# A fused mixture-of-experts layer on one core: the first token group ahead of the router, and the router in column tiles

## The chip, the cores and the metric

The kernel runs on one core of a Trainium2 chip. Its five engines run side by side, each with a queue of its own that is worked off in order: TensorE (matrix products, results in PSUM banks), VectorE, ScalarE, POOL (GpSimd) and SyncE (SP), which here issues most transfers. They meet only at semaphores. The metric is the device time of one execution in microseconds; lower is better.

## The reference

The input is x, 8 x 512 tokens of 512 values (T = 4096, H = 512). The output is x plus a layer of eight experts, two for each token, and a shared expert:

```python
logits = (x @ wt.T + repeat(g @ wg.T, s)) / 2
scores = softmax(logits); topk_w, topk_idx = top_k(scores, 2)
topk_w = topk_w / (topk_w.sum(-1) + 1e-20)
y_all[e] = (leaky(x @ w_gate[e]) * (x @ w_up[e])) @ w_down[e]      # 512 -> 256 -> 512
y = sum over k of y_all[topk_idx_k] * topk_w_k
p = (leaky(x @ sw_gate) * (x @ sw_up)) @ sw_down                    # 512 -> 512 -> 512
out = x + y + p
```

## The kernel before

**Arithmetic.** x and the gate, up and expert weights are each split into a high and a low f16 part after a scaling by a power of two, and a product is three passes (high x high, low x high, high x low). The scale comes from the sum of squares of the tensor: ScalarE or VectorE squares it with an accumulated sum, POOL adds over the partitions, VectorE makes the power (`power`, line 783). ScalarE writes the high part (`high`, line 596), VectorE the low part (`chunk_low`, line 795). The weights come in 19 chunks: SG, SU, SD (shared gate, up, down) and gu(e), dn(e) for each expert. An expert's chunk is loaded twice: once to be measured (`measure`, line 592), once to be split.

**Tokens.** They go in eight groups of 512. Four stages follow each other:

1. *Router stage* (lines 363 to 379, 620 to 634, 816 to 843, 1131 to 1147). For each group, in the order 1, 2, ..., 7, 0 (`order`), TensorE makes four f32 products of 8 x 512 logits, accumulated in one bank, and, one group later, four transposes (`logits_tr`). VectorE adds the bias and copies (line 835), VectorE or ScalarE squares the group. Group 0 is last, then the scale of all of x follows (`x_scale`), and x of group 0 is split (`x_high`, `x_low`).
2. *Early groups* 0, 1 and 2 of the shared expert (`EARLY` = 3; lines 666 to 695, 986 to 1022, 1196 to 1211). A group has four parts m, numbered s = 4g + m. For each, TensorE runs `gate_up` (24 products), ScalarE `shared_gate`, VectorE the two operations of `shared_h` (lines 965, 967), ScalarE `h_high` and VectorE line 971. Then TensorE runs `down` (48 products in four banks), and ScalarE copies the rows out (`rows_out`, which adds to p_ok). Between the parts ScalarE and VectorE measure and split the expert weights. Which chunk follows which part is written out by hand in the tables MEASURE_A, MEASURE_B, MEASURE_DOWN, HIGH_..., LOW_... (lines 54 to 62). VectorE also does the routing there: first and second choice ahead of and behind part 0, counts, positions, `tiles_of_experts` and `slots` behind group 0, `hot_tiles` and `hot_rows` in parts 4 and 5, `tile_scales` behind group 1. TensorE computes the map from slots to tokens (`slot_map`, 64 products) inside `down(1)`, into the bank of ps_g[1].
3. *Expert tiles*: 71 tiles of 128 slots. POOL gathers rows of x, ScalarE and VectorE split them, SP turns them with transposing transfers, TensorE multiplies. POOL may start once the map is there (`map_ok`), the first two gathers behind the split of gu(3), the third behind that of dn(5), since the rows land where these chunks were staged. TensorE's first tile waits for the splits of all experts but the last.
4. *Late groups* 3 to 7 of the shared expert, with the combining of the experts' rows.

x of groups 1 and 2 is loaded a second time for stage 2 (`load_x`, line 358). The constant field iota_t (128 x 4096 f16) for `hot_tiles` and `hot_rows` is written by ScalarE (line 683).

Of the kernel before, what the change touches and what calls it, by code (L numbers as in the profile page):

```python
# [59 lines left out]
LOW_A = [[], [SD], [], [], [], [], [], [], [], [], [], []]  # L60
LOW_B = [[], [], [], [], [], [], [gu(0), dn(0)], [gu(1)], [dn(3), gu(4)], [dn(4), gu(5)], [dn(5), gu(6)], [dn(6)]]
LOW_DOWN = [[], [dn(1), gu(2), dn(2), gu(3)], []]

BEHIND_MEASURED = {gu(0): gu(5), dn(0): dn(5), gu(1): gu(7), dn(1): dn(7)}
BEHIND_SPLIT = {dn(2): dn(0), gu(3): gu(1), dn(3): dn(1), gu(4): gu(2), dn(4): dn(2), dn(5): dn(3), gu(6): gu(4),
                dn(6): dn(4)}
LAST_E = NE - 1
PIECES = KH + KM

# [5 lines left out]
C_ID, C_TRI, C_IOTA, C_REV, C_SCAN, C_TOK, C_W = 0, 128, 256, 384, 392, 648, 680  # L75


def moe_kernel(nc, x, xT, wtT, wgT, condT, w_gate, w_up, w_down, sw_gate, sw_up, sw_down, consts, out):
# [7 lines left out]
    with ctx:  # L86
# [45 lines left out]
        wt_sb = sb("wt_sb", [P, KH, NE])  # L132
        wg_sb = sb("wg_sb", [G, NE])
        cond_sb = sb("cond_sb", [G, NG])
        bias_sb = sb("bias_sb", [NE, NG])
# [10 lines left out]
        squares = sb("squares", [P, CHUNKS + 1])  # L146
        sq_all = sb("sq_all", [P, CHUNKS + 1])
        half_exp = sb("half_exp", [P, CHUNKS + 1], I32)
        scale = sb("scale", [P, CHUNKS + 1])
        inv = sb("inv", [P, CHUNKS + 1])  # L150
        x_squares = sb("x_squares", [P, NG])
        inv_sh = sb("inv_sh", [P, 2])
# [7 lines left out]
        X = CHUNKS  # L160
# [12 lines left out]
        lt = gs_t[0:NE, :].rearrange("p (b t) -> p b t", b=2)  # L173
# [19 lines left out]
        def stage(n):  # L193
# [37 lines left out]
        dump = [scr[:, k * 1024:(k + 1) * 1024].bitcast(BF16) for k in range(2)]  # L231
# [5 lines left out]
        hot1, hot2, rank, tmp = s3(4), s3(5), s3(6), s3(7)  # L237
        cnt_ec = scr[:, 2048:2304].rearrange("p (e c) -> p e c", e=NE)
# [11 lines left out]
        ps_lt, ps_bias, ps_log, ps_rank, ps_cnt, ps_map = bank[6:8], bank[4], bank[5], bank[7], bank[6], bank[1]  # L250
# [9 lines left out]
        bias_mm, bias_ok = sem("bias_mm"), sem("bias_ok")  # L260
# [5 lines left out]
        counts_ok, rows_ok, map_mm, map_ok = sem("counts_ok"), sem("rows_ok"), sem("map_mm"), sem("map_ok")  # L266
        xsq_act, xsq_dve, xsum_ok, xall_ok, xscale_ok = sem("xsq_act"), sem("xsq_dve"), sem("xsum_ok"), sem("xall_ok"), sem("xscale_ok")
# [21 lines left out]
        order = list(range(1, NG)) + [0]  # L289

# [36 lines left out]
        def _(sp):  # L327
            def load_chunk(n):
                if n in BEHIND_MEASURED:
                    sp.wait_ge(sq_ok, BEHIND_MEASURED[n])  # L330
                if n in BEHIND_SPLIT:
                    sp.wait_ge(hi_ok, split_count(BEHIND_SPLIT[n]))
                    sp.wait_ge(lo_ok, split_count(BEHIND_SPLIT[n]))
# [30 lines left out]
            for j, g in enumerate(order):  # L364
# [10 lines left out]
                if j == 1:  # L375
                    load_chunk(SG)
# [938 lines left out]
```

## Time and profile before

| | us |
|---|---|
| ordinary runs | 604.45, 616.32 (median), 1547.25 |
| profiled execution | 610.01 |
| its span, first to last instruction | 608.2 |
| TensorE busy | 582.2 (96%) |
| VectorE busy | 414.1 (68%) |
| ScalarE busy | 320.5 (53%) |
| POOL busy | 194.1 (32%) |

Busy time is from the page of the profiled execution. Shares over the whole span hide that the stages have different limits; the rows below are of the first 165 us, where the code of the change runs. A row of a timeline gives start and duration in us, engine, line, operation, tiles and count; the brackets at its end tell how long the engine had been idle, and what ended that.

### The profile page before, as it was taken

What the parts mean: (1) busy time and instruction counts of PE and PEld (TensorE: products, weight loads), DVE (VectorE), ACT (ScalarE), POOL (GpSimd) and SP (SyncE); (2) the same over time, 40 slices, a digit from 0 to 9 for tenths busy, and PEclk for the clock granted to TensorE, in tenths of its full rate; (3) what the DMA queues carried; (4) which work ended last, traced back from release to release, by engine and by line L of the source; (5) the groups of instructions that cost most, each with busy time, mean ns of one, the idle gap of its engine ahead of it and who ended that gap; (6) DMA issues with size and microseconds to landing.
All of it is one profiled execution on the core that took longest, in us unless ns stands there. A gap on an engine that the chain in (4) does not pass through costs nothing.

```text
span 608.2 us, 9649 instructions
## 1 busy us (share of the span) xinstructions
PE 582.2 (96%) x2594; PEld 289.0 (48%) x2594; DVE 414.1 (68%) x899; ACT 320.5 (53%) x607; POOL 194.1 (32%) x259
## 2 busy tenths in 40 slices
PE   6899999899799999999979999999999999999997
PEld 1124645746344443444434444444445556464646
DVE  2488579898576666676655676666626869696655
ACT  2646986566476666776656566666532222222220
POOL 0000000022432233322433543343108858685400
PEclk9899999799999999999999999999999999999999
DMA  8939887373899999999999999999748696969431
GB/s 282 402 140 363 289 301 249 131 246 120 168 202 282 236 270 231 257 225 296 231 211 234 269 246 268 241 247 240 189 145 288 202 337 198 343 196 344 157 108 70
DMA packets 175681, 143.76 MB, mean 236 GB/s; under 512 B 119888, under 2 KB 136272, under 8 KB 175632
## 3 DMA queue, kind: packets, MB, share of 16 engines
q1 hardware_dynamic: 164832, 107.75, 67.5%
q0 software_dynamic: 10800, 35.40, 20.4%
q8 instruction: 26, 0.43, 0.3%
q14 instruction: 23, 0.19, 0.1%
HBM read 88.19 MB, written 27.00 MB: 189 GB/s over the span
## 4 chain that ended last, share of the span: by engine, by line
PE 53%; DMA 12%; DVE 11%; ACT 7%; issue 6%; SPq 6%; POOL 4%; DVEq 0%; POOLq 0%; ACTq 0%
PE bank L1224 17%; PE bank L1160 14%; PE bank L1177 8%; PE bank L1238 8%; PE bank L1139 4%; POOL wexp L553 3%; DMA htx<-in_xT 3%; SPq L400 2%; DMA area<-gs_t 2%; ACT wexp L594 2%; SPq L405 1%; PE bank L1190 1%; DVE htx L1032 1%; DMA htx<-xrow 1%; DMA area<-in_x,idx_e 1%
## 5 line engine op out<-in xcount | busy, mean ns | idle before, releaser
L1238 PE MATMUL bank<-wexp,area 128*128 x426 | 103.3, 379 | 5.8 <-DMA area<-gs_t 5.5
L1160 PE MATMUL bank<-htx,swgu 128*128 128x512 f16 x480 | 104.6, 379 | 0.0
L1224 PE MATMUL bank<-wexp,xb 128*128 x432 | 99.2, 379 | 2.4 <-DVE htx L1032 1.3
L1224 PE MATMUL bank<-wexp,htx 128*128 x420 | 97.8, 383 | 2.5 <-DMA htx<-xrow 2.4
L553 POOL DMA_INDIRECT wexp<-slot_rows,idx_c x64 | 69.8, 1091 | 15.2 <-issue 11.6
L514 POOL DMA_INDIRECT area<-in_x,idx_e x71 | 70.8, 997 | 11.3 <-POOL idx_e L510 8.2
L1160 PEld LDWEIGHTS bank<-htx,swgu 128*128 128x128 f16 x480 | 46.6, 98 | 56.7 <-issue 1.0
L1238 PEld LDWEIGHTS bank<-wexp,area 128*128 128x128 f16 x426 | 41.1, 98 | 57.8 <-issue 9.2
L1224 PEld LDWEIGHTS bank<-wexp,xb 128*128 128x128 f16 x432 | 41.9, 98 | 54.5 <-issue 4.8
L510 POOL COPY idx_e<-slot_tok 128x1 int32<-128x1 int32 x71 | 19.6, 276 | 151.0 <-DVE xb L979 65.8
L1224 PEld LDWEIGHTS bank<-wexp,htx 128*128 128x128 f16 x420 | 41.2, 99 | 53.8 <-issue 6.4
L1049 DVE SCALAR_TENSOR_TENSOR gs_t<-htx,h_scale,gs_t 128x256 f16<-128x256 f32 x71 | 35.5, 500 | 43.0 <-ACT gs_t L711 27.8
L1160 PE MATMUL bank<-xb,swgu 128*128 128x512 f16 x288 | 63.2, 379 | 1.5 <-DVE gs_t L967 1.1
L1177 PE MATMUL bank<-swd,ht_late 128*128 128x512 f32 x240 | 56.6, 394 | 0.1
L651 ACT ACTIVATE gs_t<-bank,inv_sh 128x512 f32<-128x512 f32 x32 | 21.8, 683 | 65.8 <-PE bank L1160 54.2
L1028 DVE SCALAR_TENSOR_TENSOR gs_t<-gs_t 128x256 f32<-128x256 f32 x71 | 34.1, 481 | 27.5 <-ACT gs_t L701 25.5
L705 ACT ACTIVATE gs_t<-htx 128x256 f32<-128x256 f32 x71 | 29.6, 417 | 42.3 <-DVE htx L1032 37.2
L1177 PEld LDWEIGHTS bank<-swd,ht_late 128*128 128x128 f32 x240 | 45.0, 188 | 10.3 <-DVE ht_late L971 0.5
L701 ACT ACTIVATE gs_t<-bank,inv_gu 128x256 f32<-128x256 f32 x71 | 33.3, 468 | 28.5 <-PE bank L1224 26.6
L718 ACT ACTIVATE area<-bank,y_scale 128x512 f32<-128x512 f32 x71 | 47.5, 669 | 1.1 <-PE bank L1238 1.1
L1160 PEld LDWEIGHTS bank<-xb,swgu 128*128 128x128 f16 x288 | 27.7, 98 | 35.9 <-DVE gs_t L967 2.1
L711 ACT ACTIVATE gs_t<-htx,h_scale 128x256 f16<-128x256 f32 x71 | 35.5, 500 | 15.0 <-DMA area<-gs_t 9.9
(158 smaller groups left out, 724.0 us busy)
## 6 DMA issues: line engine op xcount, KB each, us to landing
slot_rows<-area SPq DMA_DIRECT2D x71, 256.0 KB
htx<-in_xT SPq DMA_DIRECT2D x6, 1024.0 KB, 9.3
area<-in_x SPq DMA_DIRECT2D x20, 256.0 KB
out_dram<-area SPq DMA_DIRECT2D x20, 256.0 KB
wexp<-in_w_gate SPq DMA_DIRECT2D x9, 512.0 KB, 4.4
wexp<-in_w_up SPq DMA_DIRECT2D x9, 512.0 KB, 5.4
area<-in_w_down SPq DMA_DIRECT2D x9, 512.0 KB, 4.8
wexp<-in_xT SPq DMA_DIRECT2D x4, 1024.0 KB, 14.0
```

What stands on the lines that cost most here:

```text
L514: nc.gpsimd.indirect_dma_start(out=xg[i % R], out_offset=None, in_=x, in_offset=bass.IndirectOffsetOnAxis(ap=idx_e[:, b:b + 1], axis=0)).t ...
L553: nc.gpsimd.indirect_dma_start(out=yg[:, b, k, :], out_offset=None, in_=slot_rows, in_offset=bass.IndirectOffsetOnAxis(ap=idx_c[:, n:n + 1 ...
L701: A(ge[:, b % 2, :], ps_gu[b][:, 0:M], C, scale=inv_gu[:, bass.ds(i, 1)]).then_inc(eg_ok, 1)
L705: A(ge[:, b % 2, :], he[:, b % 2, :], ACT.Square, accum_out=h_sq[:, b:b + 1]).then_inc(hsq_ok, 1)
L711: A(hrow[:, b % 2, 0, :], he[:, b % 2, :], C, scale=h_scale[:, b:b + 1]).then_inc(ehhi_ok, 1)
L718: A(ysb[:, i % R, :], ps_y[b][:, :], C, scale=y_scale[:, b:b + 1]).then_inc(ey_ok, 1)
L1028: V.scalar_tensor_tensor(g, g, SLOPE, g, ALU.mult, ALU.max).then_inc(elg_ok, 1)
L1049: V.scalar_tensor_tensor(hrow[:, b % 2, 1, :], h, h_scale[:, c], hrow[:, b % 2, 0, :], ALU.mult, ALU.subtract).then_inc(ehlo_ok, 1)
L1160: last = mm(ps[b][:, :], swgu[:, which, wp, k, m * P:(m + 1) * P], xhl[:, xp, k, :], start=n == 0, stop=n == 3 * KH - 1)
L1177: last = mm(ps_p[t][:, :], ht[:, hp, m, t * P:(t + 1) * P], swd[:, wp, m, :], start=m == 0 and n == 0, stop=m == KS - 1 and n == 2)
L1224: last = mm(ps_gu[b][:, :], xts[b][:, xp * KH + k, :], w, start=n == 0, stop=n == 3 * KH - 1)
L1238: last = mm(ps_y[b][:, :], hts[:, b, hp * KM + m, :], w, start=n == 0, stop=n == 3 * KM - 1)
```

## The change

- **Order of the head.** Group 0 and the shared gate and up weights are loaded first; groups 1 to 7 follow in order. Group 0 has a scale of its own, X0, made from its own squares; the other groups keep the scale X of all of x.
- **Router.** The four products of a group no longer accumulate in one bank region: each goes to a column tile of its own (32 columns at partitions 32k, with wt padded from 8 to 32 columns). The turn of the logits is now a product with a 128 x 8 selection matrix (0.5 where the row modulo 32 is the expert), which sums the four tiles. The bias is one product with a matrix of ones and is added by VectorE in `first_choice`.
- **Where the routers stand.** TensorE: routers 0, 1, 2 and two turns, then the first gate-up (`first_gate_up`, with its low-weight passes last), routers 3 to 5, part 1, routers 6 and 7, part 2. The choices of the routing move to parts 2 and 3, counts and positions behind group 0, tiles and slots behind part 4, `hot_tiles` to parts 5 and 6, `hot_rows` to part 7, `tile_scales` to part 9.
- **x is kept** for groups 0, 1 and 2 (`x_home`), `load_x` is gone.
- **The slot map** moves from `down(1)` to the place ahead of part 9 in group 2, and into bank 7, one of the banks of `down`; it waits for `p_ok` at 8.
- **iota_t** and tok_h are written by POOL, ahead of the sum for X.
- The tables of chunks are rewritten: measurements start in part 2, the splits of gu(0) and dn(0) move to part 7, each later chunk mostly a part later.

```diff
-MEASURE_A = [[gu(0)], [], [gu(2)], [gu(3)], [], [gu(7)], [], [], [], [], [], []]
-MEASURE_B = [[dn(0)], [gu(1), dn(1)], [dn(2)], [], [dn(6)], [dn(7)], [], [], [], [], [], []]
-MEASURE_DOWN = [[dn(3), gu(4), dn(4), gu(5), dn(5)], [], []]
-HIGH_A = [[], [SD], [], [], [], [], [dn(0)], [dn(1)], [gu(4)], [], [dn(5)], [dn(6)]]
-HIGH_B = [[], [], [], [], [], [gu(0)], [gu(1)], [gu(2)], [dn(4)], [gu(5)], [gu(6)], []]
-HIGH_DOWN = [[], [dn(2), gu(3), dn(3)], []]
+MEASURE_A = [[], [], [gu(0)], [dn(1)], [dn(3)], [dn(4)], [dn(5)], [gu(7)], [], [], [], []]
+MEASURE_B = [[], [], [dn(0), gu(1)], [gu(2)], [gu(4)], [gu(5)], [gu(6), dn(6)], [dn(7)], [], [], [], []]
+MEASURE_DOWN = [[dn(2), gu(3)], [], []]
+HIGH_A = [[], [], [], [], [], [], [], [], [dn(2)], [dn(3)], [dn(4)], [dn(5)]]
+HIGH_B = [[], [SD], [], [], [], [], [], [gu(0), dn(0)], [gu(3)], [gu(4)], [gu(5)], [gu(6), dn(6)]]
+HIGH_DOWN = [[], [gu(1), dn(1), gu(2)], []]
+LOW_B = [[], [SD], [], [], [], [], [], [gu(0), dn(0)], [dn(2), gu(3)], [dn(3), gu(4)], [dn(4), gu(5)], [dn(5), gu(6), dn(6)]]
+LOW_DOWN = [[], [gu(1), dn(1), gu(2)], []]
...
+            for k in range(KH):
+                sp.dma_start(x_router(0)[:, k * GT:(k + 1) * GT], xT_v[:, k, 0:GT]).then_inc(x1_in[k], 16)
+            load_chunk(SG)
+            load_chunk(SU)
+            for g in range(1, NG):
+                sp.dma_start(x_router(g).rearrange("p (k t) -> p k t", k=KH), xT_v[:, :, g * GT:(g + 1) * GT]
...
+            pool.wait_ge(cst_in, 48)
+            nc.gpsimd.tensor_copy(tok_h[:, :], cst[:, C_TOK:C_TOK + NC])
+            nc.gpsimd.tensor_copy(iota_t, cst[:, C_IOTA:C_IOTA + P].unsqueeze(2).to_broadcast([P, P, NC])).then_inc(iota_ok, 1)
             pool.wait_ge(xsum_ok, 1)
...
+            square(SG)
+            x_high(0)
+            square(SU)
+            high(SG)
+            high(SU)
...
+            square_x(0)
+            dve.wait_ge(x0all_ok, 1)
+            power(sq_all[:, X0:X0 + 1], half_exp[:, X0:X0 + 1], scale[:, X0:X0 + 1], inv[:, X0:X0 + 1]).then_inc(x0scale_ok, 1)
+            chunk_scale(SG)
+            x_low(0)
+            logits_out(0)
+            chunk_scale(SU)
...
+                    last = mm(ps_lt[g % 2][k * COLS:(k + 1) * COLS, :], wt_sb[:, k, :], x_router(g)[:, k * GT:(k + 1) * GT],
+                              start=True, stop=True, tile_position=(0, k * COLS))
...
+                    last = mm(ps_log[:, c * NE:(c + 1) * NE], lt[:, g % 2, t * P:(t + 1) * P], cst[:, C_SEL:C_SEL + NE],
+                              start=True, stop=True)
...
-                pe.wait_ge(h_ok, 2 * KS)
+                pe.wait_ge(p_ok, 2 * TPG)
...
+            router(0)
+            router(1)
+            logits_tr(0)
+            router(2)
+            logits_tr(1)
+            first_gate_up()
+            for g in range(3, 6):
+                router(g)
+                logits_tr(g - 1)
+            bias_sums()
+            gate_up(1, 1, 0, first=True)
+            router(6)
+            logits_tr(5)
+            router(7)
+            logits_tr(6)
+            logits_tr(7)
             for g in range(EARLY):
                 for m in range(KS):
                     s = g * KS + m
+                    if s == KS + 1:
+                        pe.wait_ge(counts_ok, 1)
                     if s == 2 * KS + 1:
-                        pe.wait_ge(map_ok, 1)
-                    gate_up(s, m, g, first=s < 2)
...
+                        slot_map()
+                    if s >= 2:
+                        gate_up(s, m, g)
```

## Rows read from the trace of the kernel before

**Rows 1.** Timeline, ScalarE, then TensorE: start, duration, engine, line, operation, count

```profile
49.51 0.69 ACT L651 ACTIVATE gs_t<-bank,inv_sh 128x512 f32<-128x512 f32 x1 [1.84 <-PE bank L1160]
...
76.79 10.53 PE L1160 MATMUL bank<-xb,swgu 128*128 128x512 f16 x48
...
109.97 8.91 PE L1190 MATMUL bank<-wexp 128*128 128x71 f16 x64 [1.88 <-DVE gs_t L967]
118.62 5.32 PE L1177 MATMUL bank<-swd,ht_early 128*128 128x512 f32 x12
...
156.83 5.57 PE L1224 MATMUL bank<-wexp,xb 128*128 x24 [1.01 <-DMA xb<-xb]
...
164.84 6.90 PE L1224 MATMUL bank<-wexp,htx 128*128 x24 [2.44 <-DMA htx<-xrow]
```

**Rows 2.** Busy time by stretch: stretch, length, PE, PEld, DVE, ACT, POOL busy, clock, DMA

```profile
0.00:44.10 44.10, 35.88 (x98) 8.16 (x98) 21.42 (x32) 19.59 (x21) 1.37 (x7) 0.96 0.75 272
...
82.00:123.80 41.80, 38.50 (x186) 25.94 (x185) 35.06 (x45) 27.05 (x34) 1.86 (x3) 0.88 0.66 223
123.80:156.80 33.00, 32.02 (x145) 18.33 (x144) 27.19 (x28) 20.04 (x26) 9.84 (x10) 1.00 0.55 172
```

**Rows 3.** Timeline of the head, the router products of two groups

```profile
18.01 5.19 PE L1139 MATMUL bank<-htx,wt_sb 128*8 128x512 f32 x8 [2.28 <-DMA htx<-in_xT]
...
23.47 3.60 PE L1139 MATMUL bank<-wexp,wt_sb 128*8 128x512 f32 x8
```

**Rows 4.** Timeline of the head, first reads of the first group and of sw_gate

```profile
7.06 2.29 DVE L824 SCALAR_TENSOR_TENSOR wexp<-xb 128x2048 bf16<-128x2048 f32 x1 [7.06 <-DMA xb<-in_xT]
...
15.41 1.91 ACT L590 ACTIVATE swgu<-acc 128x2048 bf16<-128x2048 f32 x1 [1.24 <-DMA acc<-in_sw_gate]
```

**Rows 5.** Weight loads by shape, 0 to 157 us: busy us, mean ns | idle before

```profile
L1177 PEld LDWEIGHTS bank<-swd,ht_early 128*128 128x128 f32 x144 | 28.5, 200 | 8.2 <-DVE ht_early L971 1.4
...
L1127 PEld LDWEIGHTS bank<-cst,gs_t 8*128 8x128 f32 x32 | 2.6, 136 | 6.6 <-issue 6.0 <-DVE gs_t L835 0.6
```

**Rows 6.** VectorE by shape, 0 to 157 us

```profile
L967 DVE SCALAR_TENSOR_TENSOR gs_t<-bank,inv_sh,gs_t 128x512 f32<-128x512 f32 x12 | 9.0, 751 | 0.4
L801 DVE SCALAR_TENSOR_TENSOR wexp<-area,scale,wexp 128x1024 f16<-128x1024 f32 x7 | 9.0, 1280 | 0.0
L971 DVE TENSOR_TENSOR ht_early<-gs_t,ht_early 128x512 fp32r<-128x512 f32 x12 | 8.3, 692 | 8.2 <-ACT ht_early L655 8.2
...
L801 DVE SCALAR_TENSOR_TENSOR wexp<-wexp,scale 128x2048 f16<-128x2048 f32 x3 | 7.0, 2347 | 0.0
...
L951 DVE TENSOR_TENSOR wexp<-wexp,row_h 128x2272 f16<-128x2272 f16 x2 | 2.7, 1334 | 0.0
...
L941 DVE TENSOR_TENSOR area<-tile_cmp,inv 128x568 f32<-128x568 f32 x2 | 1.6, 778 | 0.1
```

**Rows 7.** ScalarE by shape, 0 to 157 us

```profile
L609 ACT ACTIVATE wexp<-area,scale 128x1024 f16<-128x1024 f32 x7 | 8.0, 1138 | 0.0
L645 ACT ACTIVATE xb<-acc,scale 128x512 f16<-128x512 f32 x12 | 7.7, 712 | 6.4 <-DVE inv_sh L814 6.4
...
L618 ACT ACTIVATE acc<-bank 128x512 f32<-128x512 f32 x12 | 6.5, 592 | 1.7 <-PE bank L1177 1.4
...
L609 ACT ACTIVATE wexp<-wexp,scale 128x2048 f16<-128x2048 f32 x3 | 6.0, 1995 | 0.0
...
L683 ACT ACTIVATE wexp<-cst 128x4096 f16<-128x4096 f32 x1 | 3.6, 3617 | 0.0
```

**Rows 8.** POOL by shape, the whole span

```profile
L507 POOL TENSOR_TENSOR acc<-acc,htx 128x512 f32<-128x512 f32 x12 | 15.6, 1297 | 66.3 <-DMA htx<-in_x 58.5 <-issue 7.7
```

**Rows 9.** Timeline, VectorE, tiles and slots of the routing: the first and last row

```profile
78.23 0.17 DVE L905 TENSOR_SCALAR wexp<-wexp 128x8 f32<-128x8 f32 x1
...
84.72 0.19 DVE L929 CAST tile_exp<-tile_f 1x71 int32<-1x71 f32 x1
```

**Rows 10.** Timeline, SP's queue: the first two transposing transfers of the expert tiles

```profile
153.86 2.72 SPq L400 DMA_TRANSPOSE xb<-xb  x2
```

More of the change, by code:

```diff
@@ L675, in _ @@
                         high(n)
+                    if s == 0:
+                        square_x(3)
                     h_high(s, m, ht_early)
+                    if s == 0:
+                        square_x(5)
+                        square_x(6)
+                    if s == 1:
+                        square_x(7)
                     if m == KS - 1 and g + 1 < EARLY:
@@ new lines, in x_scale, with square_x @@
+                V.tensor_scalar(inv_sh[:, 1, :], inv[:, SG:SU + 1], inv[:, X:X + 1], None, ALU.mult).then_inc(xscale_ok, 1)
+            def square_x(g):
+                if g:
+                    dve.wait_ge(xt_in[g], 16)
+                    dve.wait_ge(xsq_dve, ON_DVE.index(g))
+                else:
+                    for k in range(KH):
+                        dve.wait_ge(x1_in[k], 16)
+                V.scalar_tensor_tensor(dump[1], x_router(g), 1.0, x_router(g), ALU.mult, ALU.mult,
+                                       accum_out=x_squares[:, g:g + 1]).then_inc(xsq_dve, 1)
@@ L1117, in _, with router @@
             mm = nc.tensor.matmul
-            ident = cst[:, C_ID:C_ID + P]
             PASSES = ((0, 0), (0, 1), (1, 0))
             pe.wait_ge(wt_in, 16)
-            def logits_tr(j):
-                pe.wait_ge(lt_ok, j + 1)
+            def router(g):
+                if g:
+                    pe.wait_ge(xt_in[g], 16)
+                if g >= 2:
+                    pe.wait_ge(lt_ok, g - 1)
+                for k in range(KH):
+                    if g == 0:
+                        pe.wait_ge(x1_in[k], 16)
+                    last = mm(ps_lt[g % 2][k * COLS:(k + 1) * COLS, :], wt_sb[:, k, :], x_router(g)[:, k * GT:(k + 1) * GT],
+                              start=True, stop=True, tile_position=(0, k * COLS))
+                last.then_inc(lt_mm, 1)
@@ L1147, in _, with bias_sums, first_gate_up @@
-            logits_tr(NG - 1)
+            def bias_sums():
+                pe.wait_ge(biasin_ok, 1)
+                mm(ps_bias[:, 0:NG * NE], cst[0:G, C_ONE:C_ONE + P], bias_in[:, :, :].rearrange("p g e -> p (g e)"),
+                   start=True, stop=True).then_inc(bias_mm, 1)
+            def first_gate_up():
+                halves = ((0, ps_g[0]), (1, ps_u[0]))
+                for which, ps in halves:
+                    pe.wait_ge(hi_ok, which + 1)
+                    for k in range(KH):
+                        if which == 0:
+                            pe.wait_ge(xlo_ok, k + 1)
+                        for xp in range(2):
+                            mm(ps[:, :], swgu[:, which, 0, k, 0:P], xhl_early[:, xp, k, :], start=k == 0 and xp == 0, stop=False)
+                for which, ps in halves:
+                    pe.wait_ge(lo_ok, which + 1)
+                    for k in range(KH):
+                        last = mm(ps[:, :], swgu[:, which, 1, k, 0:P], xhl_early[:, 0, k, :], start=False, stop=k == KH - 1)
+                last.then_inc(gu_mm, 1)
```

368 lines of the change are left out of this document (180 added, 188 removed).

## The prediction

> **What bounds the kernel now.** I read four views: the busy time by stretch, the order of TensorE's work in the first 165 us, the groups of VectorE and ScalarE in the same stretch, and the arrivals at the head. The change touches only what lies ahead of the expert tiles, so what counts is when the first and the third expert product start: 156.83 and 164.84 us [rows 1]. Three stages lie before. In the router stage (0 to 44.1 us) TensorE is busy 35.9 us and makes no product of a layer [rows 2]. One group of 512 tokens costs 3.60 us there, eight records for four products, so 0.43 us a record and two records a product; after a pause the same eight took 5.19 us, 1.6 more [rows 3]. From 44.1 us on TensorE is nearly the only bound: 38.5 of 41.8 us and 32.0 of 33.0 us in the two later stretches [rows 2]. But VectorE is busy 35.1 of 41.8 us and 27.2 of 33.0 us there [rows 2]: close behind, so that work moved later can make it the bound.
>
> Marks used below, all of before [rows 1]: A, the first gate-up product done, 49.5 us (ScalarE takes it at 49.51). B, the fifth one done, half of the 48 products that start at 76.79: 76.79 + 10.53/2 = 82.1. C, the first expert product, 156.83. So A to B is 32.6 us, B to C 74.7 us. A gate-up product costs 10.53/2 = 5.25 us.
>
> **The head.** The change loads group 0 and the two shared weights first, then the other groups. sw_gate was read from 15.41 us on with 3.5 MB issued up to it, the next megabyte at 18.01 [rows 3, 4], so 2.6 us per 1.05 MB. Group 1 is now the 4.3rd megabyte: 15.41 + 0.75 x 2.6 = 17.3 us. TensorE does group 0's router at 7.06 us [rows 4] and then waits for group 1, since its queue is in order and the first gate-up stands behind the routers of groups 1 and 2.
>
> Two prices aren't in the trace. *Router of a group in four column tiles (R).* Bounds: 0.86 us (the two records of one product, if the four overlap fully) and 3.44 us (eight at 0.43, no overlap) [rows 3]. I take 2.15 us: if products start in order and both records of a product use the same tile, only the second record of one overlaps the first of the next, five slots of 0.43. The Trainium skill (TensorEngine Tiling (Array Packing), Theoretical Speedup) allows up to 4x for four such tiles, which by itself would give 0.86 us; it is the first rival below. No row of before shows tiles side by side.
>
> *Turn of the logits (T4), now four products with 128x128 f32 weights and 8 columns, for 8x128 transposes.* Taken as eight records: at least 0.08 us each (2.6 us for 32 loads of line 1127), at most 0.20 (loads of line 1177) [rows 5], so 0.65 to 1.6 us a group. I take 1.1, by the nearest row: the slot map's narrow products with full weights run at 8.91/64 = 0.139 us each [rows 1].
>
> A is then 17.3 + (2.15 + 1.6 for the pause) + 1.1 + 2.15 + 1.1 + 5.25 = 30.6 us, against 49.5. The weights don't hold it: ScalarE squares sw_gate, splits x, squares sw_up and makes both high parts (five times about 2 us from about 11 us) by 22 us; VectorE's two low parts, 2.35 us each [rows 6], end near 27 us, and only the last eight products wait for them.
>
> *iota_t moves from ScalarE (3.62 us) [rows 7] to POOL.* Its price there is between 3.6 us and eight times POOL's 128x512 add, 8 x 1.30 = 10.4 us [rows 8]. I take 5: one input, not two. From 18.5 us it ends near 23.5, and if VectorE's two-input low parts stand still meanwhile they end near 28.4, still hidden by the products before them. At 10.4 us they end near 34 and A moves by 4 us. The Trainium skill (SBUF — State Buffer, SBUF: two separate sides) says that such operations and a POOL read exclude each other for a whole instruction; by that rule those 4 us would be due if POOL is slow, and without it nothing. No row here shows the pair.
>
> **From A to B.** All that stood there stands there still (32.6 us), and TensorE gets five routers, six turns and the bias product between: 5 x 2.15 + 6 x 1.1 + 0.3 = 17.7 us. VectorE's first and second choice, which ran beside products, do so again. B = 30.6 + 32.6 + 17.7 = 80.9, against 82.1. So of 18.9 us won at A 1.2 are left at B: the routers were moved, not removed. What went for good is idle time and pauses in the old router stage, and what came in its place is the wait until 17.3 us.
>
> **From B to C, in the new order.** (a) To h_high of the eighth part: VectorE has four h parts of about 2.9 us (lines 965 and 967 at 0.75 each, the wait for ScalarE's high part and line 971 at 0.69), less 0.7; routing 78.23 to 84.91 = 6.7; hot_tiles twice 2.7 (lines 951 and 954 at 1.33 each); weights and scales 1.7 [rows 6, 9]: 24.7. TensorE has three gate-ups and three quarters of a down (11.6): 24.5. With two waits between them 25 us. (b) The slot map now waits for both groups' rows (p_ok at 8) because its bank is a down bank, and rows_out(1) stands on ScalarE behind x_high(2) 2.5, one measurement 1.1, and the high parts of gu(0), dn(0), gu(1), dn(1), gu(2), 3 x 1.9 + 2 x 1.1, and needs 2.0 itself [rows 7]: 13.5 us. TensorE has 2.9 + 5.25 of work then, so it waits some 5 us. (c) The slot map: 8.9. (d) The gate-up behind it at half pace for its first dozen, as the twelve products after it took 5.32 us for 2.9 [rows 1]: 5.25 + 2.4, and ScalarE's gate 0.6, so 8.2. (e) Now VectorE is the bound: three h parts 8.7, tile_scales (five operations, the larger 0.78) 3.5, four low parts of 1.28 and three of 2.35, less overlaps 11.5, and the first rows' low part 0.75 [rows 6]: 24.5, where TensorE has only 22. (f) From the transposes' issue at 153.86 to 156.83 [rows 1, 10]: 3.0. Sum 25 + 13.5 + 8.9 + 8.2 + 24.5 + 3.0 = 83.1 against 74.7.
>
> C = 80.9 + 83.1 = 164.0, 7.2 us later. Before, TensorE stood 2.4 us between the second and third tile for the third tile's rows; these are gathered behind dn(5)'s split, and in the new order they are nearly there when the first product starts. I give back 2 us. The shift that reaches the loop is 5.2 us. x of groups 1 and 2 is not loaded again, 2 MB less: worth nothing, as no wait for it stands in the stretch. Behind C nothing is changed.
>
> The profiled execution took 610.01 us (span 608.2); 610 + 5.2 = 615 us. The two ordinary runs shown were 604.45 and 616.32, the median, so they lie on both sides of the profiled one; the forecast says about 1% slower than whatever the kernel before takes beside it.
>
> **The rivals.** *The four tiles overlap fully and turns are cheap:* R 0.86, T4 0.65. A is near 28, held by the weights' low parts; the routers' price falls to 8.5, but VectorE's square and logits_out of line with ScalarE's square_x(3) cost TensorE 2.3 us; B = 28 + 32.6 + 8.5 + 2.3 = 71.4. C = 154.5, third tile 4.4 us earlier: 606 us. For it: the four products write different partitions. Against: two records per product. The Trainium skill's rule above would speak for it.
>
> *No overlap:* R 3.44. A = 17.3 + 5.2 + 1.1 + 3.6 + 1.1 + 5.25 = 33.5; B = 33.5 + 32.6 + 17.2 + 6.9 = 90.2; C = 173.3, and 14.5 us later in the loop: 624 us, slower by over 2%.
>
> *VectorE and ScalarE keep up (the other side):* if the slot map finds its bank free and the tail (e) hides under TensorE, B to C stays 74.7 us as before. With cheap routers C is 69.1 + 74.7 = 143.8, 13 us earlier: 597 us, faster by over 2%. It decides from where (b) falls below 8.2 us and (e) below 22. For it: VectorE idles 5.8 of the last 33 us now [rows 2]. Against: one low part and all tile scales move behind the slot map.
>
> **Numbers.** The forecast has 0.50, full overlap 0.20, no overlap 0.18, both queues keeping up 0.12. The likeliest alone spans 608 to 620 (T4 at its ends moves B by 3 us, iota by 4 at most). The range for 8 in 10 is 599 to 627: it drops the half of the last rival and the far end of the third. Two per cent, 12 us, is about what a measurement can tell from no change. Faster by over 2%: 0.13, nearly all of the last rival. Slower by over 2% (above 622): most of no overlap and a tail of the forecast, 0.19. Within: 0.68.
>
> **What would show it.** Eight records of a router: span 2.15 us (0.86 or 3.44 decide the rivals). Eight records of a turn near 0.14 us apart. First gate-up read by ScalarE near 31 us. Fifth done near 81. Slot map starting near 120, with TensorE idle about 5 us before, and waiting for ScalarE's acc rows. VectorE without a pause from there to the first expert product near 164. The prediction is wrong if the first gate-up comes after 36 us, if the slot map finds no wait, or if TensorE, not VectorE, ends last ahead of the experts.

## The result: 3% slower, and the profile after

The changed kernel takes 626.22 us (median of 10 runs, 620.08 to 634.11), the kernel before 611.92 beside it: a ratio of 1.0299, 95% interval [1.0248, 1.0349]. The forecast was about 1% slower than the kernel before, 615 us by the profiled execution, within 2% of no change. An execution is now and then some per cent slower whatever the kernel, and a ratio compares only the others, so it is not the quotient of two medians. The profiled execution took 623.33 us (span 621.5), 13.3 us more than the one of before.

TensorE in the first 190 us of the changed kernel, from the timeline (L1177 router, L1187 turn of the logits, L1222 gate-up, L1254 slot map, L1241 down, L1307 expert product):

```profile
16.88 1.94 PE L1177 MATMUL bank<-wexp 128*32 128x512 f32 x8 [8.09 <-DMA wexp<-in_xT]
18.75 1.88 PE L1187 MATMUL bank<-cst,wexp 128*128 128x8 f32 x8
...
31.22 1.06 PE L1177 MATMUL bank<-wexp 128*32 128x512 f32 x8
32.21 1.06 PE L1187 MATMUL bank<-cst,wexp 128*128 128x8 f32 x8
...
35.80 1.06 PE L1187 MATMUL bank<-cst,wexp 128*128 128x8 f32 x8 [1.53 <-DVE wexp L848]
...
40.21 7.53 PE L1222 MATMUL bank<-xb,swgu 128*128 128x512 f16 x24
...
52.01 1.95 PE L1187 MATMUL bank<-cst,wexp 128*128 128x8 f32 x16 [1.30 <-DVE wexp L848]
53.82 12.21 PE L1222 MATMUL bank<-xb,swgu 128*128 128x512 f16 x48
...
77.02 15.71 PE L1222 MATMUL bank<-xb,swgu 128*128 128x512 f16 x72
...
121.33 8.85 PE L1254 MATMUL bank<-wexp 128*128 128x71 f16 x64 [5.27 <-ACT acc L630]
...
156.71 3.01 PE L1241 MATMUL bank<-swd,ht_early 128*128 128x512 f32 x12 [1.14 <-DVE ht_early L989]
167.43 7.06 PE L1307 MATMUL bank<-wexp,xb 128*128 x24 [7.71 <-DMA xb<-xb]
174.33 5.34 PE L1307 MATMUL bank<-wexp,htx 128*128 x24
```

Timeline of the other engines of the changed kernel: POOL's iota and the small VectorE operation beside it, ScalarE's first read of a gate-up product, the gather of the third tile's rows, and the transposing transfers of the first two tiles:

```profile
18.39 3.60 POOL L508 CAST wexp<-cst 128x4096 f16<-128x4096 f32 x1
18.70 3.32 DVE L1012 TENSOR_SCALAR inv_sh<-inv 128x2 f32<-128x2 f32 x1
...
31.32 0.69 ACT L659 ACTIVATE gs_t<-bank,inv_sh 128x512 f32<-128x512 f32 x1 [7.50 <-PE bank L1208]
...
160.42 1.84 POOL L524 DMA_INDIRECT area<-in_x,idx_e  x1 [0.16 <-POOL idx_e L520]
162.58 2.78 SPq L405 DMA_TRANSPOSE xb<-xb  x2
```

Busy time by stretch after (columns as in [rows 2]: stretch, length, PE, PEld, DVE, ACT, POOL, granted clock, DMA share, GB/s):

```profile
31.00:37.80 6.80, 5.27 (x43) 2.43 (x41) 3.33 (x5) 6.38 (x7) 0.00 (x0) 1.00 0.67 245
37.80:44.00 6.20, 6.20 (x23) 3.61 (x20) 4.23 (x5) 0.61 (x2) 0.00 (x0) 0.50 0.00 0
...
31.00:45.00 14.00, 12.47 (x65) 6.46 (x64) 8.57 (x10) 6.99 (x8) 0.00 (x0) 0.76 0.33 119
45.00:60.00 15.00, 13.70 (x74) 6.62 (x73) 8.61 (x15) 5.42 (x6) 0.00 (x0) 0.89 0.70 228
60.00:85.00 25.00, 25.00 (x115) 15.24 (x114) 16.05 (x34) 19.59 (x30) 0.38 (x1) 1.00 1.03 335
```

The reader is to see three things. The head did what it was meant to: the first gate-up is read at 31.32, not 49.51 [rows 1], and a router behind the first gate-up costs 1.06 us, not 3.60 [rows 3] (the two ahead of it took 1.94 each). But the same 24 products of a gate-up that cost 5.25 us before [rows 1] take 7.53 at 40 us, and 48 take 12.21 for 10.53, while the granted clock is 0.76 and 0.89 of 2.4 GHz. A lower mean here is a part of the stretch at the lower level, 1.2 GHz: from 31 to 37.8 us the clock is 1.00, from 37.8 to 44 us 0.50. In the router stage before it stood at 0.96 [rows 2]. And behind the fifth gate-up a wait of 5.27 us on ScalarE's acc rows and one of 7.71 on the transposes have come.

The marks of the prediction in all kernels but e11 (only its head is read), in us, each from the timeline of one profiled execution. B, the fifth gate-up done, is a third of 15.71 us behind the start of its row; "issue" is the transposing transfers' row; "third" is the start of the third tile's products; "rest" is the span less C:

```
                 ratio   gate-up 1   B     map   issue   C      C-issue  third  rest
before             -        -       82.1  110.0  153.9  156.8    3.0    164.8  451.4
changed          1.030    7.53      82.3  121.3  162.6  167.4    4.9    174.3  454.1
e1  scales       1.022    7.23      84.7  124.0  161.6  169.1    7.5    176.3  449.1
e2  bank         1.030    7.29      85.0  118.7  160.9  168.0    7.2    175.9  459.2
e3  order        1.034    5.34      84.4  123.5  164.6  170.2    5.6    178.3  458.0
e4  one tile     1.036    5.35      88.6  127.8  168.7  176.2    7.5    183.3  457.6
e5  dn5          1.028    8.01      84.4  124.0  167.4  171.3    3.9    178.5  456.1
e6  hold         1.029    7.96      84.4  124.0  166.1  169.7    3.6    180.9  451.2
e7  double       1.023    5.35      79.3  119.6  160.8  167.8    7.0    175.3  454.8
e8  three        1.012    7.50      82.4  116.0  157.6  161.2    3.6    168.6  449.7
e9  first best   1.003    5.35      79.3  113.0  149.8  158.9    9.1    165.8  448.9
e10 tail         1.011    7.24      84.9  118.5  155.4  164.5    9.1    172.3  454.5
e12 double+hold  1.013    5.35      76.9  117.0  158.6  162.1    3.5    173.6  457.5
e13 second best  0.998    5.35      77.0  110.6  147.5  153.4    5.9    160.2  450.1
e14 double+three 1.009    5.35      82.4  116.0  157.6  161.2    3.6    168.2  447.5
```

### The profile page after: what moved, and what is told of

Read it like the earlier page. It is cut to its first block, busy times and chain, and to the rows that moved or that the text cites. A ratio compares the mean times of both kernels' runs of the same rounds, so it can differ in the third digit from the quotient of the medians.

```text
span 621.5 us, 9717 instructions
## 1 busy us (share of the span) xinstructions
PE 576.1 (93%) x2626; PEld 293.0 (47%) x2626; DVE 413.6 (67%) x902; ACT 318.3 (51%) x607; POOL 200.2 (32%) x262
## 4 chain that ended last, share of the span: by engine, by line
PE 48%; DMA 14%; DVE 13%; SPq 11%; ACT 7%; issue 6%; POOL 1%; DVEq 0%; ACTq 0%; POOLq 0%
PE bank L1222 22%; PE bank L1241 10%; PE bank L1307 8%; DMA area<-gs_t 5%; SPq L405 4%; PE bank L1321 4%; SPq L410 3%; DMA htx<-in_xT 2%; DVE wexp L819 2%; SPq L398 2%; DMA htx<-in_w_down 2%; DVE htx L1079 1%; DMA htx<-in_w_up 1%; PE bank L1254 1%; DMA acc<-in_sw_gate 1%
## 5 line engine op out<-in xcount | busy, mean ns | idle before, releaser
L1307 PE MATMUL bank<-wexp,xb 128*128 x432 | 100.9, 384 | 8.3 <-DMA xb<-xb 7.7
L1222 PE MATMUL bank<-htx,swgu 128*128 128x512 f16 x480 | 104.6, 379 | 0.0
L1307 PE MATMUL bank<-wexp,htx 128*128 x420 | 96.2, 379 | 0.7 <-issue 0.7
L1222 PEld LDWEIGHTS bank<-htx,swgu 128*128 128x128 f16 x480 | 46.7, 98 | 56.7 <-issue 1.0
L1307 PEld LDWEIGHTS bank<-wexp,xb 128*128 128x128 f16 x432 | 42.1, 99 | 62.8 <-issue 15.4
L1307 PEld LDWEIGHTS bank<-wexp,htx 128*128 128x128 f16 x420 | 40.7, 98 | 51.3 <-issue 3.3
L1222 PE MATMUL bank<-xb,swgu 128*128 128x512 f16 x264 | 63.5, 404 | 1.4 <-DVE gs_t L987 1.4
L1241 PE MATMUL bank<-swd,ht_late 128*128 128x512 f32 x240 | 56.3, 394 | 0.0
L1075 DVE SCALAR_TENSOR_TENSOR gs_t<-gs_t 128x256 f32<-128x256 f32 x71 | 31.9, 449 | 27.9 <-ACT gs_t L719 25.7
L1241 PEld LDWEIGHTS bank<-swd,ht_late 128*128 128x128 f32 x240 | 45.1, 188 | 9.9
L985 DVE SCALAR_TENSOR_TENSOR gs_t<-gs_t 128x512 f32<-128x512 f32 x32 | 22.0, 688 | 40.1 <-ACT gs_t L659 38.3
L736 ACT ACTIVATE area<-bank,y_scale 128x512 f32<-128x512 f32 x71 | 47.4, 668 | 1.5 <-PE bank L1321 1.5
```

Source lines behind the costliest of these rows:

```text
L736: A(ysb[:, i % R, :], ps_y[b][:, :], C, scale=y_scale[:, b:b + 1]).then_inc(ey_ok, 1)
L1075: V.scalar_tensor_tensor(g, g, SLOPE, g, ALU.mult, ALU.max).then_inc(elg_ok, 1)
L1222: last = mm(ps[b][:, :], swgu[:, which, wp, k, m * P:(m + 1) * P], xhl[:, xp, k, :], start=n == 0, stop=n == 3 * KH - 1)
L1241: last = mm(ps_p[t][:, :], ht[:, hp, m, t * P:(t + 1) * P], swd[:, wp, m, :], start=m == 0 and n == 0, stop=m == KS - 1 and n == 2)
L1307: last = mm(ps_gu[b][:, :], xts[b][:, xp * KH + k, :], w, start=n == 0, stop=n == 3 * KH - 1)
```

## The experiments

All start from the changed kernel. Ratios are to the kernel before on the same chip.

**e1: the tile scales ahead of the slot map.**

```diff
                         tile_hots()
+                        tile_scales(1)
-                    if s == 2 * KS + 1:
-                        tile_scales(1)
```

> One edit to the changed kernel: tile_scales (five VectorE operations, 3.5 us) runs behind tile_hots in part 8, where VectorE waits about 6 us for TensorE beside the slot map, in place of part 9. Theory (VectorE is the bound from the slot map to the first expert product): the first expert product comes 3 to 3.5 us earlier, 164 us in place of 167.43, and the ratio to the kernel before falls by 0.005 or 0.006 from 1.030. Rival (TensorE or the transposing transfers end last there): no change, within 1 us.

Measured: 621.3 us, 1.0222 [1.0134, 1.0310]. From B to the issue 76.9 us for 80.3: VectorE's tail was worth the 3.4 us expected. But the transposes then took 7.5 us, and from B to C it was 84.4 us for 85.2: most of the gain stopped at the next wait. The ratio is 0.8% better than the changed kernel's, with intervals that overlap.

**e2: the map's bank from a gate bank, the wait for the second group's rows gone.**

```diff
-        ..., ps_map = ..., bank[7]
+        ..., ps_map = ..., bank[3]
-                pe.wait_ge(p_ok, 2 * TPG)
+                pe.wait_ge(h_ok, 2 * KS)
```

> One edit to the changed kernel: the slot map is written to the bank of ps_u[1], free at that time, and waits for h_ok at 8 in place of p_ok at 8; VectorE reads it behind part 8's h. Theory (the map's wait for ScalarE's rows costs TensorE 5.3 us and all of it reaches the experts): the slot map starts near 116 us in place of 121.33, the first expert product comes about 5 us earlier, ratio about 1.021. Rival (VectorE's and ScalarE's splitting of chunks sets the end whatever TensorE does): the map starts earlier, the first expert product moves by less than 2 us.

The edit also lets VectorE read the map in part 8, and TensorE waits for that ahead of the up products of part 9. Measured: 626.69 us, 1.0300 [1.0222, 1.0379]. The slot map starts without a wait:

```profile
118.69 8.86 PE L1256 MATMUL bank<-wexp 128*128 128x71 f16 x64
```

It starts 33.6 us behind B instead of 39.1, but the issue only 75.8 instead of 80.3, and C 83.0 instead of 85.2; the ratio doesn't move. The wait of 5.27 us was real and, removed alone, bought nothing that the measured time shows; the transposes took 7.2 us here for 4.9.

**e3: the second gate-up ahead of the routers.**

```diff
             first_gate_up()
+            gate_up(1, 1, 0, first=True)
             for g in range(3, 6):
...
             bias_sums()
-            gate_up(1, 1, 0, first=True)
```

> One edit to the changed kernel: TensorE runs part 1's gate-up straight behind the first gate-up, and routers 3 to 5 after it. Theory (TensorE's clock falls in the short router and turn products and the gate-up behind them pays: 7.53 us in place of 5.25): that gate-up takes about 5.3 us and the fifth one ends 1 to 2.5 us earlier, near 80.5 us in place of 82.4. Rival (the fall comes from the stretch itself and only hits the next products): the loss shows up in part 2's gate-up, total unchanged within 0.5 us.

Measured: 628.02 us, 1.0338 [1.0271, 1.0405]. That gate-up now runs at full clock, and the loss moves to the next products:

```profile
31.77 5.34 PE L1222 MATMUL bank<-xb,swgu 128*128 128x512 f16 x24
...
51.87 3.58 PE L1187 MATMUL bank<-cst,wexp 128*128 128x8 f32 x16 [5.46 <-DVE wexp L848]
```

**e4: the router in one tile again (32 rows).**

```diff
-                    last = mm(ps_lt[g % 2][k * COLS:(k + 1) * COLS, :], ..., start=True, stop=True, tile_position=(0, k * COLS))
+                    last = mm(ps_lt[g % 2][0:COLS, :], ..., start=k == 0, stop=k == KH - 1)
```

> One edit to the changed kernel: the four products of a router accumulate in one column tile (32 partitions) as in the kernel before, and the turn reads 32 rows. Theory (four tiles overlap, so a router costs 1.06 us at full clock; in one tile it costs 3.44): seven routers cost 2.4 us more each, 17 us, of which clock and waits give back some 5; fifth gate-up done near 93 us, ratio 1.045 to 1.05. Rival (with longer router products the clock stays at its upper level and nothing is lost): fifth gate-up done near 85 us, ratio near 1.035.

The copy and the turn of the logits use the 32 rows alone. Measured: 630.32 us, 1.0360 [1.0285, 1.0436]. From the timeline and the stretches of e4:

```profile
32.63 3.62 PE L1177 MATMUL bank<-wexp 128*32 128x512 f32 x8
...
46.59 5.35 PE L1222 MATMUL bank<-xb,swgu 128*128 128x512 f16 x24
```

```profile
31.00:45.00 14.00, 14.00 (x48) 4.90 (x46) 3.40 (x5) 6.99 (x8) 0.00 (x0) 1.00 0.31 113
45.00:60.00 15.00, 15.00 (x60) 6.12 (x59) 8.29 (x10) 5.01 (x5) 0.00 (x0) 1.00 0.24 75
```

The column tiles save 3.62 - 1.06 = 2.56 us a router, 12.8 us over the five between A and B. B is only 6.3 us later without them, between the 93 us of the theory and the 85 of the rival, and the ratio, 0.6% more with intervals that overlap, is the rival's. Between A and B only 4.9 us of the 12.8 are left, 56.0 us for 51.1. The rest is in the rows: with one tile TensorE never waits there, the clock is 1.00, and the gate-ups cost 5.35 again.

**e5: the split of down product 5 a part earlier; e6: the third tile's gather held back.** Both ask whether that gather slows the transposes: e5 puts it 8 us ahead of them, e6 behind them.

```diff
-HIGH_A = [..., [dn(4)], [dn(5)]]
+HIGH_A = [..., [dn(4)], []]
-HIGH_B = [..., [gu(5)], [gu(6), dn(6)]]
+HIGH_B = [..., [gu(5), dn(5)], [gu(6), dn(6)]]
```

```diff
                 if b == 2:
+                    pool.wait_ge(xts_in[1], 16)
```

> The split of down product 5 is listed one part earlier (part 10 instead of 11), so the gather of the third tile's rows is issued some 6 us earlier, as it was long before the transposing transfers in the kernel before. Theory: the transposes took 4.85 us in the changed kernel and 3.0 us before because the gather of the third tile runs beside them; with the gather gone ahead they take about 3 us again and the first expert product starts 2 us earlier or more, measured from the fifth gate-up done (85.2 us in the changed kernel's profile, then about 83). Rival: the transposes are slow for another reason (the weights that stream in, the lower clock), then they stay at 4.8 us or more and the first expert product stays where it was. Time: theory 1 to 2 us less than the changed kernel, rival the same.

> GpSimd issues the gather of the third tile's rows only when the second transposing transfer has landed. Theory (the gather is what slows the transposes): they take about 3 us, the first expert product starts about 2 us earlier, and the third tile waits for its rows by 2 to 4 us, so that the time stays within 2 us of the changed kernel. Rival (another reason): the transposes stay at 4.8 us or more and the third tile's wait comes on top, 2 to 4 us slower.

Measured: e5 626.68 us, 1.0277 [1.0192, 1.0362]; e6 624.57 us, 1.0293 [1.0221, 1.0366]. The transposes took 3.9 and 3.6 us instead of 4.9 (7.5 and 7.2 in e1 and e2). In e5 the issue itself came 2.7 us later, measured from B: VectorE idled 7.56 us beside the slot map instead of 6.09, and then 1.20 us for ScalarE's high part at its end. Only the second belongs to the edit; in e6, which changes nothing there, VectorE idled 7.45 us too and the issue was 1.4 us later. In e6 the third tile waited for its rows:

```profile
180.91 7.04 PE L1308 MATMUL bank<-wexp,htx 128*128 x24 [3.08 <-DMA htx<-xrow]
```

Both agree with the theory, by one execution each: the gather just ahead is what slows them. Moving it alone pays nothing that the intervals show.

**e7: the router products issued twice.** For groups 1 to 7 each product is written twice, with the same result.

```diff
-                for k in range(KH):
+                for n in range(KH if g == 0 else 2 * KH):
+                    k = n % KH
```

> Each of the four column-tile products of a router is issued twice for groups 1 to 7; the result is the same. Seven times about 1 us of products are added to TensorE, five of them between the first and the fifth gate-up. Theory (TensorE does so little between 25 and 50 us that its clock is lowered, and that costs the head some 4 us): with more products the granted clock stays near 1.0 from 31 to 60 us, the gate-up of part 1 takes 5.3 us instead of 7.5 and those of parts 2 and 3 10.5 instead of 12.2, and the fifth gate-up is done no later than in the changed kernel (82.3). Rival: the clock falls all the same, and the fifth gate-up is done 5 us later or more, 87 us.

Measured: 624.44 us, 1.0231 [1.0145, 1.0317]. Timeline, then stretches of e7:

```profile
34.71 1.92 PE L1178 MATMUL bank<-wexp 128*32 128x512 f32 x16
36.56 1.06 PE L1188 MATMUL bank<-cst,wexp 128*128 128x8 f32 x8
...
40.76 5.35 PE L1223 MATMUL bank<-xb,swgu 128*128 128x512 f16 x24
...
52.55 10.52 PE L1223 MATMUL bank<-xb,swgu 128*128 128x512 f16 x48
```

```profile
31.00:45.00 14.00, 14.00 (x99) 6.63 (x98) 8.11 (x10) 6.99 (x8) 0.00 (x0) 1.00 0.30 110
45.00:60.00 15.00, 15.00 (x97) 7.33 (x95) 10.73 (x19) 7.50 (x8) 0.00 (x0) 1.00 0.78 258
```

More work on TensorE, and B is 2.9 us earlier: 5 x 0.86 = 4.3 us of products added, against 3.9 of gate-ups at full clock, 2.8 of waits now filled, and 0.8 of a turn. B alone scatters by as much from execution to execution; from A to B the gain is clear: 47.4 us in all five kernels with doubled routers, 51.0 to 52.7 in the eight that issue them once into four tiles. The ratio is lower with doubling in all four pairs that differ in nothing else, by 0.3 to 1.7% (e7, e14, e9 and e12 against the changed kernel, e8, e10 and e6; the intervals of three pairs overlap). C stayed where it was, since the transposes took 7.0 us, with a gather 2.2 us ahead of them:

```profile
158.63 1.85 POOL L524 DMA_INDIRECT area<-in_x,idx_e  x1 [0.16 <-POOL idx_e L520]
```

**e8: the edits of e1, e2 and e5 together.**

> Three edits together: the tile scales made in part 8, ahead of the slot map, the map's bank taken from a free gate bank with the wait for the second group's rows gone, and the split of down product 5 a part earlier. Theory (the loss behind the fifth gate-up is VectorE's tail, ScalarE's rows ahead of the map, and the slow transposes, each on its own): from the fifth gate-up done to the first expert product about 78 us instead of 85, and a ratio to the kernel before of 1.01. Rival (they lean on one another, or the rest lies in the expert tiles behind): the first expert product comes 5 us earlier or more but the ratio stays at 1.02 or above.

Measured: 614.28 us, 1.0115 [1.0050, 1.0181]. From B to C 78.9 us instead of 85.2. Singly the three gave 0.8, 0 and 0.2%; together 1.8%, though the intervals are near 0.8% wide to each side. In the profiles each alone handed most of its gain to the next holder.

```profile
116.03 8.86 PE L1255 MATMUL bank<-wexp 128*128 128x71 f16 x64
...
161.24 6.79 PE L1308 MATMUL bank<-wexp,xb 128*128 x24 [6.49 <-DMA xb<-xb]
```

**e9 and e10: the last two splits behind the first rows of the expert tiles**, e9 with the doubled routers, e10 without; both on top of e8.

```diff
-HIGH_DOWN = [[], [gu(1), dn(1), gu(2)], []]
+HIGH_DOWN = [[], [gu(1), dn(1), gu(2)], [gu(6), dn(6)]]        # LOW_DOWN likewise
...
                     for i in range(2):
                         x_high_e(i)
+                    rows_out(g)
                 for n in HIGH_DOWN[g]:
                     high(n)
```

> The three edits of e8 (tile scales ahead of the slot map, its bank from a gate, the split of down product 5 a part earlier), the router products of groups 1 to 7 issued twice, and the last two splits (6) moved behind the first rows of the expert tiles on ScalarE and VectorE. Theory (what the change gained at the head is lost to the clock and to VectorE's tail, and both can be had back): fifth gate-up done at 79 us, first expert product at 154 to 155 against 156.8 in the kernel before, and a ratio of 0.995 to 1.00. Rival (the moved splits come out in the expert tiles, or the clock falls later instead): the first expert product is as early, but the ratio stays at 1.01.

> The three edits of e8 and the last two splits (6) moved behind the first rows of the expert tiles, router products issued once. Theory (VectorE's last 3.6 us of splits stand on the path to the transposes): the transposes are issued 71.5 us after the fifth gate-up instead of 75.2, the first expert product comes at 157 to 159 and the ratio is 1.005. Rival (ScalarE's own work or the down products end last there): the transposes move by less than 1.5 us and the ratio stays at 1.011.

Measured: e9 613.10 us, 1.0025 [0.9987, 1.0063]; e10 617.72 us, 1.0105 [1.0059, 1.0150]. The issue moved as the theory had it: 70.4 us behind B instead of 75.2. C did not, and what TensorE waits for has changed:

```profile
158.88 7.11 PE L1311 MATMUL bank<-wexp,xb 128*128 x24 [7.22 <-issue]
```

Nothing in the profile releases it ("issue"). The code does: ahead of its expert tiles TensorE waits for `lo_ok` at `gu(LAST_E)`, every split up to down 6. VectorE ends that at 157.76, after standing idle for ScalarE, which does rows_out(2) first:

```profile
154.21 2.35 DVE L821 SCALAR_TENSOR_TENSOR wexp<-wexp,scale 128x2048 f16<-128x2048 f32 x1 [4.30 <-ACT wexp L621]
...
156.48 1.28 DVE L821 SCALAR_TENSOR_TENSOR wexp<-area,scale,wexp 128x1024 f16<-128x1024 f32 x1
```

**e11: doubled for groups 1 to 3 only** (`2 * KH if 1 <= g <= 3 else KH`).

> The changed kernel with the router products issued twice for groups 1 to 3 only, those right behind the first gate-up. Theory (what lowers the clock is the row of short products with gaps between 31 and 41 us): the gate-up of part 1 takes 5.3 us, and the fifth gate-up is done at 78 us, even earlier than with all groups doubled (79.3), since groups 4 and 5 save 1.8 us. Rival (each later pair of routers lowers the clock again): the gate-ups of parts 2 and 3 take 12 us again and the fifth is done at 80 us or later.

Measured: 626.65 us, 1.0167 [1.0098, 1.0236]; its executions scatter from 619.0 to 630.8, so only the head of its profile is read. The rival came true: gate-up 1 took 6.74 us, the 48 products 12.21, and B was 81.7, not 78. Doubling the first routers alone doesn't hold the clock.

**e12: doubled, and the gather held back.**

> Router products issued twice for groups 1 to 7 as in e7, and the gather of the third tile's rows held back until the transposes have landed as in e6. In e7 the transposes took 7.0 us with a gather issued 2.2 us ahead of them. Theory (that gather slows them): 3.6 us now, the first expert product 3.4 us earlier than in e7, 164.4, and a wait of 3 us ahead of the third tile. Rival (chance, or the weights' transfers): 5 us or more with no gather near. The time is the same as e7's either way within 2 us.

Measured: 619.98 us, 1.0125 [1.0077, 1.0174]. Against e7 the held gather is the only edit, and the transposes took 3.5 us for 7.0. The third tile waited 3.6 us, as expected. The time was to be e7's within 2 us and is 4.5 us less; 2.4 us of that lie in the profiles ahead of B, where the edit changes nothing.

**e13: e9 with ScalarE's splits ahead of rows_out(2); e14: e8 with doubled routers.**

> As e9, but ScalarE makes the high parts of the last two splits (6) ahead of the second rows_out instead of behind it. In e9 the transposes were done at about 153 us, but the first expert product began only at 158.9, 1.1 us after VectorE's last low part, which TensorE awaits before any expert tile; VectorE had stood idle 4.3 us before it for ScalarE. Theory (VectorE's two last splits hold the start, and ScalarE's rows_out held them): the idle time falls to 1 us or less, the last low part ends at 154.5, the first expert product starts at 155.5, and the ratio is 0.995 to 1.00. Rival (the transposes or the acc rows hold it next): the start stays at 157 us or later, or the fourth product waits for the rows, and the ratio stays at e9's 1.0025.

> The three edits of e8 and the router products of groups 1 to 7 issued twice, with the last splits where the change has them. Theory (the clock of the head and the three edits add up): fifth gate-up done at 79.3 us, first expert product 78.9 us later as in e8, 158.2, and a ratio of 1.006. Rival (the gain at the head is lost again behind it): the first expert product at 160 us or later and a ratio of 1.01.

Measured: e13 608.80 us, 0.9981 [0.9938, 1.0025]; e14 615.16 us, 1.0088 [1.0043, 1.0133]. In e13 VectorE's idle time fell to 1.09 us, C came at 153.4, 5.9 us behind the issue where e9 had 9.1, and 76.4 behind B where e9 had 79.6:

```profile
153.36 7.04 PE L1309 MATMUL bank<-wexp,xb 128*128 x24 [3.99 <-issue]
```

That is the best version, and it only equals the kernel before. In e14 the 24 and 48 products took 5.35 and 10.52 us, but B was 82.4, like e8's, and C 161.2, the rival's (160 or later) and not the 158.2 of the theory: the routers and turns ahead of the first gate-up, doubled, took the times of the lower clock, and the first gate-up began at 27.68, not 24.27 as in e13. (The last row is cut off by the end of the window.)

```profile
22.37 3.64 PE L1177 MATMUL bank<-wexp 128*32 128x512 f32 x16
25.95 1.88 PE L1187 MATMUL bank<-cst,wexp 128*128 128x8 f32 x8
27.68 4.52 PE L1204 MATMUL bank<-xb,swgu 128*128 128x512 f16 x11
```

In e13 the same turn took 1.06 us. The head's start differs in this way from run to run, and B with it by 5 us: 77.0 (e12, e13), 79.3 (e7, e9), 82.4 (e14), all with the same head. What sets when the clock rises there no run isolates.

## Why the prediction was wrong, point by point

None of the three signs that would have made the prediction wrong came: the first gate-up was read at 31.32, the map waited 5.27 us, and VectorE ended last, at 162.74, 3.0 us behind TensorE's products. The signs didn't cover the steps that failed.

**The head, A.** Forecast 30.6, measured 31.2: right as a sum, by luck. The sum had 1.6 us for one pause. TensorE waited 8.09 us for group 1, and all that followed ran at the time of the lower clock until about 27.5 us: two turns 1.88 us each for 1.1, the first gate-up 6.8 for 5.25. The cheaper routers made up for it. The profile of this execution gives a clock of 1.00 there, that of e8 0.50, with the same times of the products; I go by the times. The stretch from 17 to 26 us in the changed kernel, then in e8:

```profile
17.00:26.00 9.00, 8.83 (x36) 4.36 (x37) 8.25 (x8) 6.83 (x8) 4.14 (x3) 1.00 1.05 386
```

```profile
17.00:26.00 9.00, 8.81 (x36) 4.48 (x37) 8.25 (x9) 6.93 (x8) 4.14 (x3) 0.50 1.05 386
```

*Router of a group in four column tiles (R)*, 2.15 us, was wrong: 1.06 at full clock and 1.94 at the lower one. The argument that two records of a product share a tile and so leave five slots is refuted; the tiles overlap nearly in full. One tile with the same 32 rows takes 3.62 (e4), so 3.4 times. The Trainium skill (TensorEngine Tiling (Array Packing), Theoretical Speedup) has up to 4x for four tiles; the trace agrees: 3.62 / 1.06 is within it.

*Turn of the logits (T4)*, 1.1 us, was right at full clock, 1.06, and wrong at the lower one, 1.88: three of the eight up to B ran slowly.

**iota_t on POOL.** Taken as 5 us, measured 3.60, at the lower bound, and hidden. While it ran, VectorE's inv_sh of two columns took 3.32 us; the same operation took 0.23 in the kernel before. The next turn waited 0.17 us for it. The Trainium skill (SBUF — State Buffer, SBUF: two separate sides) says that a POOL operation and a VectorE operation in a two-port mode, or with two SBUF inputs, exclude each other for a whole instruction; the trace agrees, 3.32 beside 3.60, though it doesn't show the mode. The low parts came later, so the sum's case of them was not met.

**A to B.** Forecast 50.3 us, measured 51.1, by errors that nearly cancel. The routers cost 5.4 us less than the sum had; waits of 1.53 and 1.30 on logits_out and 4.0 us of slower gate-ups (7.53 - 5.25 and 12.21 - 10.5) were in no term. This is the first failed step: "All that stood there stands there still (32.6 us)". The products stand there still, not their clock. TensorE did short products from 31 to 37.8 us, with a wait of 1.53 us, at a granted clock of 1.00; from there to 44 us the clock was 0.50, and the heavy products behind paid. e4 and e7, with TensorE busy throughout, keep 1.00 and 5.35. And the profiled head was a good one: e1, e2, e5, e6 and e10, whose head is unchanged, had B at 84.4 to 85.0, 2 to 3 us later, and 52.5 to 52.7 us from A to B; e8 had 82.4 and 51.1. Whether that is why the median lies 2.9 us above the profiled execution isn't shown; before the change it lies 1.9 above. The full-overlap rival's 71.4 never came.

**B to the transposes.** (a) and (b) gave 38.5 us to the slot map with some 5 of waiting for ScalarE's acc rows: 39.1 measured, waiting 5.27. (c) 8.9: 8.85. (d) and (e) gave 32.7 us from the map's end to the issue: 162.58 - 130.18 = 32.4. Right, with VectorE the bound of the tail (e1: its tile scales are worth 3.4 us). It was not "without a pause", though: beside the slot map it idled 6.09 us, the place that e1 used.

**(f), the transposes, 3.0 us.** Failed: 4.85, and 7.0 to 7.5 in e1, e2, e4 and e7. The step said that the third tile's rows "are gathered behind dn(5)'s split" and counted that as a gain only. In the kernel before the gather was issued 4.5 us ahead of the transposes (timeline, POOL):

```profile
149.33 1.25 POOL L514 DMA_INDIRECT area<-in_x,idx_e  x1 [0.16 <-POOL idx_e L510]
```

Now it comes at 160.42, 2.2 us ahead of them. e12 against e7 shows what that does: 3.5 us without that gather, 7.0 with it.

**The third tile.** 2 us were given back, 1.1 came: from C to the third tile 6.9 us after, 8.0 before.

**"Behind C nothing is changed".** Not so in time: from the third tile to the end 447.2 us against 443.4. TensorE's waits for the transposed gs_t rose with it. Longest waits of TensorE from 150 us on, before and then after (us in total, times, longest):

```profile
PE bank L1238 <- DMA area<-gs_t: 5.5, 5, 2.7
```

```profile
PE bank L1321 <- DMA area<-gs_t: 8.5, 6, 3.3
```

Why the tiles behind wait more in some kernels stays open: the rest behind C lies between 447.5 and 459.2 us over the runs, with the kernel before (451.4) and the changed one (454.1) both inside, and no edit was aimed at it. So it isn't shown either that the change causes these 3.8 us.

**The sum.** Of the span's 13.3 us, 5.2 were forecast; 3.4 more lay in C (1.4 in B, 1.9 in the transposes), 0.9 in the third tile, 3.8 behind it. The sum's direction was right, and the missing terms went the same way. So the steps that failed are the clock of the gate-ups, put at nothing (4.0 us, hidden in the profile by cheaper routers), the transposes (f), and the term behind C, put at nothing too, whose cause stays open.

**The rivals.** Full overlap was the true state of the tiles, and its time, 606 us, was still wrong, since the clock, the waits and turns of 1.06 us and more for its 0.65 took the gain. "No overlap" is what e4 built: B 88.6 for its 90.2. "VectorE and ScalarE keep up" asked for (b) below 8.2 us and (e) below 22; e13 comes near it: the map starts 33.6 us behind B, which with (a) at 25 leaves 8.6 for (b), and from the map's end to the issue it is 28.0 us, with (d) at 8.2 leaving 19.8 for (e). It reaches 0.998, not the 597 us of the rival, whose B was 69.1.

## What to carry to other kernels

Work taken off TensorE by packing is worth its products, in these runs, only if TensorE has something to do in their place. Here five routers lost 12.8 us, and between A and B pauses, a lower granted clock and slower turns took 7.9 of it back; cost the products that follow a thinned stretch at both clock levels. When work is moved back ahead of a fixed hand-over, list every holder of the hand-over (bank, tail, gather beside the transposes, the last wait on all splits): removing them one at a time showed at most 0.8%, three together 1.8% (e8), and these with doubled routers and the last splits moved 3.2% (e13).

## What the runs showed of the hardware

- Four column tiles of f32 products with 128x32 weights: 1.06 us for four products of 512 columns, 3.62 in one tile.
- Issuing those products twice, 1.92 us instead of 1.06, kept the granted clock at 1.00 from 31 to 60 us (e7) and made the way from the first to the fifth gate-up 47.4 us long in five kernels, for 51.0 to 52.7 in eight without.
- Two transposing transfers of 128x512 took 3.0 to 3.9 us from issue to the product where no row gather was issued in the 4 us ahead, and 4.9 to 7.5 with one issued 2.2 us ahead (the changed kernel, e1 to e4 and e7); e9, e10 and e13 don't count, since the last split held their first product. What sets the size within that range is open.
- VectorE on a 128x2 f32 operation: 0.23 us alone, 3.32 beside POOL's 3.60 us cast (3.24 in e1, 3.35 in e8).
